# DLRM with a two-layer interaction network: first subtraction ahead of the comparisons, folds across the two sets by identity matmuls

## The edit

Five things change. VectorE subtracts the first part of the small tables before the first four comparisons, not after them, and the second before the other four. ScalarE rounds the third part before it empties the 8th part of `v` (it was the 10th). The folds across the two sets leave VectorE: after the last part of `v` is emptied, PE sums them in eight bank fills, each one identity matmul of what is there and then one identity matmul for each addition (64 matmuls, 6,760 columns in all, 8 of them of 252 to 364 columns that start a fill, 8 of 252 or 294 that cross the halves, and 48 of 13 to 91). ScalarE copies each finished fill back to `v`, behind the parts of `v` and ahead of its share of the block diagonal. Last, the extra blocks and those of set a are transposed before those of set w, and none of the three waits for VectorE's folds across the sets.

```diff
@@ -153,7 +153,7 @@
 
 W2_PARTS = ((0, 7), (7, NF))
 PICK0_BEFORE = 13
-ROUNDED_BEFORE = (1, 9)
+ROUNDED_BEFORE = (1, 7)
 
 PER = 4
 FILLS = NS // PER
@@ -166,7 +166,7 @@
 VT_OF_W = block_runs((VT_W, VT_EXTRA))
 VT_OF_EXTRA = block_runs((VT_EXTRA, VT_ONE[0]))
 VT_OF_A = block_runs((VT_A, VT_W))
-VT_LATER = VT_OF_W + VT_OF_EXTRA + VT_OF_A
+VT_LATER = VT_OF_EXTRA + VT_OF_A + VT_OF_W
 
 
 def v_and_runs():
@@ -183,14 +183,23 @@
 V_FILL0 = 0
 EARLY = v_and_runs()
 V_FILL = [V_FILL0 + EARLY.index(j) for j in range(NF)]
-PRE = V_FILL0 + len(EARLY)
+FOLD0 = V_FILL0 + len(EARLY)
+
+
+
+
+FOLDS = [(x, f, n, r, m) for x in (0, 1) for f, n, r, m in (
+    (0, NA, 0, HALF2), (0, NA, HALF2, CROSSED - HALF2), (0, N1, CROSSED, N1 * N2), (N1, N2, CROSSED, N1 * N2))]
+PRE = FOLD0 + len(FOLDS)
 ADDED_FILL0 = PRE + NFILL
 TILE1 = ADDED_FILL0 + len(VT_LATER)
 
 
 def vt_run(n):
 
-    if V_FILL0 <= n < PRE:
+    if FOLD0 <= n < PRE:
+        return None
+    if V_FILL0 <= n < FOLD0:
         return EARLY[n - V_FILL0] if isinstance(EARLY[n - V_FILL0], tuple) else None
     return VT_LATER[n - ADDED_FILL0] if ADDED_FILL0 <= n < TILE1 else None
 
@@ -371,6 +380,12 @@
 
         block = ctx.enter_context(nc.Block())
 
+        def folded_part(i):
+
+            x, f, n, r, m = FOLDS[i]
+            to = (NA * VS + f * VS + r) if x == 0 else (f * VS + WW + r)
+            return view(v, to, [(VS, n), (1, m)]), view(ring_of(FOLD0 + i), 0, [(m, n), (1, m)])
+
         def last_field_parts():
 
             rows = [IN_W + sum(LAST[:b]) for b in range(EXTRA + 1)]
@@ -536,10 +551,10 @@
             dve.wait_ge(rows_counted, 1)
             nc.vector.tensor_copy(row_of[:], row_ids[:]).then_inc(rows_ready, 1)
             dve.wait_ge(rows_ready, 1)
+            subtract_part(0)
             choose(0, 0, CHUNKS // 2)
-            subtract_part(0)
+            subtract_part(1)
             choose(0, CHUNKS // 2)
-            subtract_part(1)
 
             def blocks_of(x, par):
 
@@ -648,27 +663,6 @@
                                         f + j * VS + c + CROSSED + p - N1, [(N2, N1), (VS + 1, m)])
                 last.then_inc(v_folding, 1)
 
-            def fold_aa_with_w(turned):
-
-                for r, p, q, dims in pair_runs():
-                    if turned and p == q:
-                        continue
-                    p, q, dims = (q, p, [(m, dr, dq, dp) for m, dr, dp, dq in dims]) if turned else (p, q, dims)
-                    last = add_to_v(NA * VS + r, [(VS, NW)] + [(dr, m) for m, dr, dp, dq in dims],
-                                    p * VS + AW + q, [(NA, NW)] + [(dp * VS + dq, m) for m, dr, dp, dq in dims])
-                last.then_inc(v_folding, 1)
-
-            def fold_ww_with_a(turned):
-
-                for r, p, q, dims in pair_runs():
-                    if turned and p == q:
-                        continue
-                    p, q, dims = (q, p, [(m, dr, dq, dp) for m, dr, dp, dq in dims]) if turned else (p, q, dims)
-                    last = add_to_v(WW + r, [(VS, NA)] + [(dr, m) for m, dr, dp, dq in dims],
-                                    (NA + p) * VS + AW + q * NA,
-                                    [(1, NA)] + [(dp * VS + dq * NA, m) for m, dr, dp, dq in dims])
-                last.then_inc(v_folding, 1)
-
             def fold_a():
 
 
@@ -683,15 +677,6 @@
                 fold_kept(1, False)
                 dve.wait_ge(v_folding, 3)
                 fold_kept(1, True)
-
-            def fold_v():
-
-                fold_ww_with_a(False)
-                dve.wait_ge(v_folding, 5)
-                fold_ww_with_a(True)
-                fold_aa_with_w(False)
-                dve.wait_ge(v_folding, 7)
-                fold_aa_with_w(True)
 
             def split_dense_weights():
 
@@ -712,7 +697,6 @@
             fold_w()
             form_pairs(1, 0, 0)
             choose(1)
-            fold_v()
             add_parts(1, 1)
             form_pairs(0, 1, 1)
             form_pairs(1, 1, 1)
@@ -773,7 +757,7 @@
 
             def pack_w():
 
-                act.wait_ge(v_folding, 6)
+                act.wait_ge(v_folding, 4)
                 pack(WW + ROWS[1], [(VS, NA), (1, CROSSED - IN_A)], IN_A, [(VS, NA), (1, CROSSED - IN_A)])
                 pack(VS - IN_W, [(VS, NA), (1, IN_W)], NA * VS + WW, [(VS, NA), (1, IN_W)]).then_inc(v_packed, 1)
 
@@ -787,7 +771,6 @@
 
             def pack_a():
 
-                act.wait_ge(v_folding, 8)
                 pack(NA * VS + AW, [(VS, NW), (1, IN_A)], 0, [(VS, NW), (1, IN_A)])
                 pack(NA * VS + P - 1, [(VS, NW)], ONE, [(VS, NW)]).then_inc(v_packed, 1)
 
@@ -829,11 +812,9 @@
                     empty_h1(t - 1)
                 empty_products(t, FILLS, NFILL)
                 if first:
-                    n = ADDED_FILL0 + len(VT_OF_W)
                     pack_w()
-                    empty_vt(ADDED_FILL0, n)
                     pack_a()
-                    empty_vt(n, TILE1)
+                    empty_vt(ADDED_FILL0, TILE1)
                 if last:
                     move_last_field(t)
                 if not last:
@@ -869,6 +850,9 @@
                 copy(v[:, j * VS:j * VS + NV], ring_of(V_FILL[j])[:, 0:NV]).then_inc(emptied_s, 1)
                 if vt_run(V_FILL[j] + 1) in VT_OF_W1:
                     empty_vt(V_FILL[j] + 1, V_FILL[j] + 2)
+            for i in range(len(FOLDS)):
+                act.wait_ge(fills, FOLD0 + i + 1)
+                copy(*folded_part(i)).then_inc(emptied_s, 1)
             act.wait_ge(mlp_in, MLP_LOADS * 16)
             nc.scalar.mul(b2k[:], b2_sb[:], float(K)).then_inc(b2_scaled, 1)
             act.wait_ge(bd_cleared, 1)
@@ -1023,6 +1007,29 @@
                         mm = pe.transpose(ring_of(n)[0:rows, P * (b - b0):P * (b - b0) + P], src, ident[:])
                     mm.then_inc(fills, 1)
 
+            def fold(i):
+
+                x, f, n, r0, rows = FOLDS[i]
+                dst, bank = folded_part(i)
+                early_slot(FOLD0 + i)
+                pe.matmul(bank, ident[:], dst, start=True, stop=False)
+                terms = []
+                for r, p, q, dims in pair_runs():
+                    if not r0 <= r < r0 + rows:
+                        continue
+                    terms += [(r, p, q, dims)]
+                    if p != q:
+                        terms += [(r, q, p, [(m, dr, dq, dp) for m, dr, dp, dq in dims])]
+                for k, (r, p, q, dims) in enumerate(terms):
+                    if x == 0:
+                        src = view(v, p * VS + AW + q + f * NA, [(NA, n)] + [(dp * VS + dq, m) for m, dr, dp, dq in dims])
+                    else:
+                        src = view(v, (NA + p) * VS + AW + q * NA + f,
+                                   [(1, n)] + [(dp * VS + dq * NA, m) for m, dr, dp, dq in dims])
+                    mm = pe.matmul(view(ring_of(FOLD0 + i), r - r0, [(rows, n)] + [(dr, m) for m, dr, dp, dq in dims]),
+                                   ident[:], src, start=False, stop=k == len(terms) - 1)
+                mm.then_inc(fills, 1)
+
             def tile(t, par, first=False, last=False):
 
                 products(t, par, 0, FILLS)
@@ -1035,9 +1042,8 @@
                     pick(t + 1)
                 if first:
                     n = ADDED_FILL0
-                    for i, runs in enumerate((VT_OF_W, VT_OF_EXTRA, VT_OF_A)):
-                        pe.wait_ge(v_folding, 8 if i == 2 else 6)
-                        pe.wait_ge(v_packed, i + 1)
+                    for i, runs in enumerate((VT_OF_EXTRA, VT_OF_A, VT_OF_W)):
+                        pe.wait_ge(v_packed, min(i + 2, 3))
                         turn_v(n, n + len(runs))
                         n += len(runs)
 
@@ -1055,7 +1061,7 @@
 
             pe.wait_ge(ident_ready, 1)
             pe.wait_ge(w1_spare, 1)
-            for n in range(V_FILL0, PRE):
+            for n in range(V_FILL0, FOLD0):
                 if vt_run(n):
                     turn_v(n, n + 1)
                 else:
@@ -1067,6 +1073,9 @@
                     early_slot(n)
                     pe.matmul(ring_of(n)[:, 0:NV], w2t[:, EARLY[n - V_FILL0], :], w1s[:, 0:NV],
                               start=True, stop=True).then_inc(fills, 1)
+            pe.wait_ge(emptied_s, FOLD0)
+            for i in range(len(FOLDS)):
+                fold(i)
             tile(0, 0, first=True)
             with pe.Fori(1, NT - 1, 2) as t:
                 for u in range(2):
```

## The program it belongs to

```python
def cin_layer(x_prev, x0, W, b):
    return jnp.einsum('bik,bjk,hij->bhk', x_prev, x0, W) + b[None, :, None]
...
e  = jnp.stack([tbl_f[ids[:, f]] for f in range(26)], axis=1)     # 1024 x 26 x 32
x1 = cin_layer(e, e, W1, b1)                                      # W1: 128 x 26 x 26
x2 = cin_layer(x1, e, W2, b2)                                     # W2: 128 x 128 x 26
z  = jnp.sum(jnp.concatenate([x1, x2], axis=1), axis=-1)          # 1024 x 256
h  = jnp.concatenate([z, dense_ctx], axis=1)
h  = jnp.maximum(h @ W_top1 + b_top1, 0.0)
h  = jnp.maximum(h @ W_top2 + b_top2, 0.0)
y  = h @ W_top3
```

## Where the time went without the edit

| | |
|---|---|
| median of 3 runs | 257.16 us (257.13 to 258.13) |
| profiled execution: its own time / its span | 257.37 us / 255.3 us |
| busy: PE / VectorE / ScalarE / GpSimd | 231.0 / 176.3 / 158.0 / 161.5 us |
| first product of tile 0 on PE / of tile 1 / of tile 2 | 41.66 / 71.71 / 97.28 us |
| first matmul of tile 0's interactions on PE | 64.23 us |
| folds across the sets on VectorE (52 additions) | 49.86 to 61.07 us |
| PE busy, 33.0 to 41.6 us | 0.11 of 8.60 us, granted clock 0.69 |
| PE busy, 66.0 to 255.3 us | 186.25 of 189.30 us, granted clock 1.00 |

### Profiler output for the unedited kernel

How to read it: one execution, slowest core, us unless ns; L and a number is a source line. 1 busy time by engine, 2 the same in 40 slices (tenths; PEclk the granted TensorE clock), 3 DMA queues, 4 the chain that set the end, 5 groups by cost and what they waited for, 6 DMA issues and landing times.

```text
span 255.3 us, 5969 instructions
## 1 busy us (share of the span) xinstructions
PE 231.0 (90%) x2246; PEld 218.6 (86%) x2246; DVE 176.3 (69%) x410; ACT 158.0 (62%) x280; POOL 161.5 (63%) x167
## 2 busy tenths in 40 slices
PE   0859914996999999999999999999999999999995
PEld 0437604995999999999999999999999999999994
DVE  4692999999994199819981998299829972990101
ACT  5467888677866486648664866486638663866301
POOL 2778777788777777777777777777777774000000
PEclk9979985899999999999999999999999999999999
DMA  6971110134303421342134213421342032102110
GB/s 250 364 281 13 17 11 12 15 77 131 60 12 81 111 46 15 76 112 45 13 80 110 43 14 78 110 44 13 77 110 44 13 79 47 28 4 66 41 26 1
DMA packets 16463, 17.68 MB, mean 69 GB/s; under 512 B 4344, under 2 KB 13800, under 8 KB 16320
## 3 DMA queue, kind: packets, MB, share of 16 engines
q1 hardware_dynamic: 10674, 13.44, 19.1%
q0 software_dynamic: 5120, 2.63, 7.6%
q10 hardware_dynamic: 654, 1.42, 1.5%
HBM read 11.50 MB, written 0.70 MB: 48 GB/s over the span
## 4 chain that ended last, share of the span: by engine, by line
PE 61%; DVE 3%; issue 1%; DVEq 0%
PE ring L910 28%; PE z_ps L924 14%; PE h_ps L984 5%; PE h_ps L957 5%; PE h_ps L950 3%; PE z_ps L931 2%; DVE pairs L579 1%; PE z_ps L939 1%; PE ring L957 1%; PE z_ps L950 1%; PE h_ps L961 1%; PE z_ps L941 1%; DVE bd L574 1%; DVE xe L554 0%; DVE own L558 0%
## 5 line engine op out<-in xcount | busy, mean ns | idle before, releaser
L460 POOL DMA_INDIRECT emb<-in_tbl,ids_now x160 | 160.7, 1005 | 52.2 <-issue 48.2
L910 PE MATMUL ring<-bd,pairs 128*91 128x108 f32 (+1 forms) x1024 | 100.2, 260 | 8.7 <-DVE bd L574 8.5
L910 PEld LDWEIGHTS ring<-bd,pairs 128*91 128x91 f32 (+1 forms) x1024 | 98.0, 169 | 10.0 <-issue 9.6
L741 ACT ACTIVATE prod<-ring 91x432 f32<-91x432 f32 (+1 forms) x128 | 67.4, 529 | 24.8 <-PE ring L910 24.5
L741 ACT ACTIVATE bd<-xe 32x416 f32<-32x416 f32 x48 | 46.7, 973 | 25.7 <-DVE xe L554 25.3
L579 DVE TENSOR_TENSOR pairs<-own,xe 128x896 f32<-128x896 f32 (+1 forms) x64 | 54.7, 913 | 0.6 <-PE ring L910 0.2
L924 PEld LDWEIGHTS z_ps<-prod,vt 128*128 128x128 f32 x416 | 47.6, 192 | 1.4 <-ACT vt L741 1.1
L924 PE MATMUL z_ps<-prod,vt 128*128 128x128 f32 x416 | 47.8, 276 | 0.9 <-ACT vt L741 0.9
L501 DVE TENSOR_SCALAR chosen<-ids_across,row_of 125x768 bf16<-125x768 int32 x64 | 39.5, 685 | 2.6 <-DMA ids_across<-in_picked_ids 2.1
L511 DVE TENSOR_REDUCE emb<-h_ps 128x160 f32<-128x480 f32 x8 | 5.2, 656 | 43.3 <-PE z_ps L950 34.6
L1068 PE MATMUL ring<-w1s,w2t 128*128 128x365 f32 x52 | 21.0, 562 | 10.2 <-DVE w1s L533 7.5
(11 more groups left out here) (64 smaller groups left out, 155.9 us busy)
## 6 DMA issues: line engine op xcount, KB each, us to landing
ids_across<-in_picked_ids SPq DMA_DIRECT2D x8, 384.0 KB
emb<-in_tbl,ids_now POOLq DMA_INDIRECT x160
extra_sb<-prod SPq DMA_DIRECT2D x24, 78.0 KB
prod<-prod SPq DMA_DIRECT2D x8, 175.5 KB
w2t<-in_L_rec_W SPq DMA_DIRECT2D x1, 1216.0 KB, 10.7
prod<-prod SPq DMA_DIRECT2D x8, 143.0 KB
wt_sb<-in_W_top SPq DMA_DIRECT2D x2, 512.0 KB, 12.9
prod<-in_small_tables ACTq DMA_DIRECT2D x1, 768.0 KB, 6.4
```

The source lines that it names most:

```text
L460: pool.indirect_dma_start(out=emb[par][:, K * f:K * f + K], out_offset=None, in_=tables[f][:, :], in_offset=bass.IndirectOffsetOnAxis(ap=i ...
L741: return nc.scalar.activation(dst, src, ACT.Copy)
L910: mm = pe.matmul(tile_bank(t, m)[0:ROWS[x], u * NJ * NG:(u + 1) * NJ * NG], pairs[:, s, ROW0[x]:ROW0[x] + ROWS[x]], bd[par][:, s].rearrang ...
```

## Expected

Up to 65 us chains between engines bind the kernel, with PE full behind them. First product +9.3 us, about 1.5 us given back, stated sum +7.5 us: 264.7 us, 8 times in 10 between 260.5 and 270.0.

## On the chip

Run time went up by 5.8%.

The changed kernel takes 272.25 us (271.33 to 272.88), the kernel before 257.14 us in the same comparison: 1.058 times as long, 95% interval 1.055 to 1.062. The profiled execution took 271.33 us with a span of 269.3 us.

What follows compares the result with a forecast made beforehand.

Steps and rivals of the forecast that it cites:

- ScalarE's order: ScalarE fills the block diagonal behind the last fold's copy, so PE idles some 6.4 us between folds and first product.
- The lookup and the emptying of `v`: Tile 0's start: first lookup 3 to 4 us earlier than 22.47 us, `v` empty at about 30 us instead of 33.5.
- The length of the folds: Folds on PE: 11.7 us for 6,760 columns, 14.5 us in all with weight loads, ending near 44.5 us.
- Slow records behind the gap: Tile 0's products after PE's idle gap: slow records expected again, 14.38 us for 128 products.
- Behind the products: After tile 0's products: the missing wait for VectorE and one joined stretch of transposes give back about 1.5 us.
- The forecast's account of how the kernel might turn out faster: Folds 11.3 us, first product at 46.7 us, PE's clock stays up, 4.5 us back: 255.5 us; faster by over 0.5%: 0.04.

## Afterwards

### Why the forecast had the direction right and the size wrong

The forecast was 264.7 us, 7.5 us over the kernel before, and the kernel takes 272.25 us, 15.1 us over it.

**Main cause.** The folds across the two sets, which cost PE 1.69 us of waiting when VectorE did them, now stand on PE ahead of tile 0's products with 22.2 us (29.84 to 52.05 us). Without the 56 adding matmuls, everything else of the change in place, the kernel took 254.46 us: they alone cost 17.8 us, and the first product moved by 17.6 us. ScalarE's order has a cost of its own: its part of the block diagonal stands behind the last fold's copy. With the diagonal filled ahead of the copies the kernel took 264.84 us, 7.4 us less. (Between the spans of the profiled executions these two differences are 16.2 and 6.4 us.) In the trace the first product's time is the sum of three pieces, 29.84 us until `v` is empty, 22.2 us of folds and 6.2 us of waiting for the diagonal, for 41.66 us before. With the additions gone the gap of 6.3 us stays and yet the kernel is 2.6 us faster than before: what makes the change slow is the additions' time on PE, and the gap is dear because it stands behind them.

**The lookup and the emptying of `v`: right.** The forecast had the first lookup 3 to 4 us earlier and `v` empty at about 30 us. The trace shows the lookup at 18.64 for 22.47 us and the folds' start at 29.84 us. Done alone, with the folds still on VectorE, this part brought the kernel to 255.79 us, with an interval that includes no change. In its trace the first product was 3.7 us earlier and tile 1 only 1.3 us: PE waited 2.29 us for the folds instead of 1.69 us, and behind the wait the granted clock was 0.51 instead of 1.00, so that the interactions took 7.80 us instead of 6.07 us.

**The length of the folds: wrong, and this is the step that failed.** The forecast was 14.5 us, and they took 22.2 us, 7.7 us more. The total was 7.6 us too low, but that the two agree so well is chance, as the sum by the trace below shows. The forecast took 1.73 ns for each of 6,760 columns, from a matmul that reads 365 contiguous columns, and 2.8 us more for weight loads. Two rates were mis-sized:

- The 48 short additions took 11.0 us. By columns alone they would be 3.8 us, with the allowance for weight loads 6.6 us. Their price is that of the load: one fp32 matmul is two records, each loads 128 columns of weights again, and 0.112 us passes from one record to the next whether 13 or 65 columns move, 0.224 us for an addition. With 64 columns of weights loaded it was 0.058 us for the shortest. The Trainium skill, "TensorE: Matmul & The Clock Gate", section "LDWEIGHTS (loading the stationary operand)", gives a load as its columns over 1.2 GHz, thus, as an estimate, 107 ns for 128 and 53 ns for 64. The trace agrees, with 112 and 58 ns.
- The eight additions across the halves took 6.6 us instead of 3.8 us by columns. Twelve of their sixteen records read with an innermost step that is not one element (13 or 402 fp32), at 1.7 ns a column of a record; the four with a step of one took 0.9 ns. With contiguous reading all took 0.84 ns and the eight 3.7 us. The Trainium skill, "Advanced Engine Details and Errata", section "Memory Cachelines", says that SBUF has lines of 16 bytes and that full speed needs at least two hits on a line. This case agrees: its steps are 52 and 1,608 bytes, and the rate is half.

The excess is 4.4 us (11.0 - 6.6) for the short ones, 2.8 us (6.6 - 3.8) across the halves, and 0.5 us for the starting matmuls and the drain, 7.7 us in all.

**ScalarE's order: right.** Forecast was a gap of 6.4 us; the trace has 6.19 us, and with the diagonal filled first there was none.

**Slow records behind the gap: right that they come, for a shorter time.** The forecast left the 128 products at the 14.4 us of the kernel before. They took 13.5 us (58.24 to 71.72), and some 12.2 us in later tiles. The windows of the changed kernel show it (stretch, its length, PE busy (x), and behind the engines the granted clock):

```profile
52.10:58.20 6.10, 0.00 (x0) 0.00 (x0) 0.00 (x0) 6.02 (x9) 4.58 (x6) 0.68 0.09 12
58.20:61.20 3.00, 2.96 (x17) 3.00 (x18) 0.00 (x0) 3.00 (x1) 2.39 (x3) 0.51 0.12 16
61.20:72.20 11.00, 11.00 (x130) 11.00 (x129) 0.00 (x0) 8.21 (x18) 8.26 (x10) 1.00 0.25 54
```

In the gap and behind it the granted clock falls from 1.00 (2.4 GHz) to 0.51, the level of 1.2 GHz: 17 matmul records were seen in 3.0 us at that level, 130 in the next 11.0 us.

With the diagonal filled ahead of the copies, where no gap stood ahead of the products, the granted clock was 1.00 from 49.0 to 65.2 us.

**Behind the products: right.** 1.5 us were forecast to come back. From the end of the products to the first matmul of the interactions it was 8.2 us (56.04 to 64.23) before and is 6.7 us now (71.72 to 78.40), 1.5 us less.

**The sum by the trace.** The first product is 16.6 us later, the products themselves 0.9 us shorter, what stands behind them 1.5 us shorter: 14.2 us at tile 1, as measured there. The forecast's own terms, 9.3 less 1.5 us, make 7.8 us and not the 7.5 us that it gave, so at tile 1 it is 6.4 us short: 7.3 us at the first product, nearly all of it the folds' length, less the 0.9 us of the products. The medians differ by 1 us more than the profiled executions, and with the slip of 0.3 us this brings the miss to 7.6 us. The forecast's account of how the kernel might turn out faster has a slip too: it puts the folds at 11.3 us by columns alone, where 1.73 ns a column makes 11.7 us.

**What VectorE's freed time was worth.** Little: it lost 11.2 us of additions and then waited 27.06 us for PE's next lookup. Only where VectorE had been PE's last wait, 1.69 us (behind VectorE's last fold ScalarE still had to pack `v`), was anything to be had.

### What to carry to other kernels

Before sums move from VectorE to matmuls with an identity, price one addition on each: here 52 took 11.2 us on VectorE, 0.22 us each and beside PE's products, and 56 took 17.6 us on PE, 0.31 us each and ahead of them. Price a short matmul by its weight load, and a strided moving operand by the innermost step, not by the columns of a contiguous one. And when an engine's work is moved, read what stands behind the new work in each engine's own order: in the kernel before, PE's last wait for the block diagonal was for VectorE's part, and behind the folds the order of ScalarE's 5.7 us part cost 7.4 us. Last, look at the granted clock behind a wait of PE: with the subtraction moved alone, 0.6 us more of waiting came with 2.7 us of slower matmuls behind it.

### What was not expected of the hardware

- A strided fp32 moving operand runs at half the rate: 0.51 us against 0.247 us for a record of 294 columns, the same shape and the same place in PSUM.
- Re-loading the same identity for each matmul is not free and not hidden under a short matmul: 0.112 us for each of the two records of an fp32 matmul.
- Some gathers on GpSimd take 1.9 to 2.9 us instead of the median 0.94 us. In the kernel before, four did, from 51.88 to 61.90 us, while VectorE did the folds across the sets; with the earlier subtraction alone, where these folds ran from 45.87 to 57.1 us, gathers at 47.12, 53.30 and 55.52 us did. But in both kernels with the earlier subtraction one at 9.4 or 9.5 us took 2.3 us, and in the changed kernel one at 30.55 us took 1.9 us, with no such fold on VectorE. The cause stays open; no run here was made for it.
